# Causal attention: weighted sums moved to the end of each key block, and future probabilities set to zero by GpSimd instead of a mask product on the scores

### What does this kernel compute?

```
x   = L0_attn_x                       # 4 x 2048 x 512, float32
q, k, v = layernorm(x) @ Wq, Wk, Wv   # 16 heads of 32
scores = einsum(q, k) * tril(ones)    # future scores become 0, not -inf
attn   = softmax(scores / sqrt(2048))
x = x + (attn @ v) @ Wo
x = x + ffn(layernorm(x))             # a short "thought" per batch, then a gate on every row
```

### What was edited?

The mask products of the scores go. After ScalarE has made all four heads' probabilities of a diagonal block, GpSimd overwrites the future entries of its 128x128 corner in all four heads with zeros in one operation (`cut_future`), and `tops` and GpSimd's pair sums wait for that. A block has four positions in place of six: the four scores with their side products come first, and then `tops`, and in every second block `bottoms` right behind it. GpSimd's queue takes the cuts of a pair of blocks ahead of the pair's sum; in the first step of a group the cut of block 2 stands ahead of `divide`.

```diff
-POSITIONS = 6
-SCORE_AT = {0: 0, 1: 1, 3: 2, 4: 3}
-TOP_AT, BOTTOM_AT = 2, 5
-TILE_AT, TURN_AT = (0, 1, 3, 4), 3
+POSITIONS = HG
+TILE_AT, TURN_AT = (0, 1, 2, 3), 2
...
+            def cut_future(i, ls, j):
+
+                c = ls % TC
+                w0 = P * (j - RT * c)
+                corner = probs[:, probs_buffer(ls, j), :, w0:w0 + P]
+                pool.wait_ge(probs_ready, HG * (slot_no(i, ls, j) + 1))
+                nc.gpsimd.nop(nofuse=True)
+                pool.affine_select(out=corner, in_=corner, compare_op=ALU.is_ge, fill=0.0, base=0,
+                                   pattern=[[0, HG], [1, P]], channel_multiplier=-1).then_inc(cut_ready, 1)
...
             def add_pair(i, ls, k):
...
-                pool.wait_ge(probs_ready, HG * (slot_no(i, ls, j) + 1))
+                if j >= RT * c:
+                    pool.wait_ge(cut_ready, cuts_no(i, ls, j) + 1)
+                else:
+                    pool.wait_ge(probs_ready, HG * (slot_no(i, ls, j) + 1))
...
                     for k in range(STEP_SLOTS[ls] // 2):
+                        for j in (2 * k, 2 * k + 1):
+                            if j >= RT * c and (c, j) != (0, 2):
+                                cut_future(i, ls, j)
                         add_pair(i, ls, k)
                         if k == 0:
...
+                            if c == 0:
+                                cut_future(i, ls, 2)
                             if has_before:
                                 divide(*before)
...
                 last = nc.tensor.matmul(ps_scores[:, bank, w0:CH], k_stack[0:STACK, par, h, j * P:(j + 1) * P],
-                                        q_stack[0:STACK, c, h, w0:CH], start=True, stop=not masked)
-                if masked:
-                    last = nc.tensor.matmul(ps_scores[:, bank, w0:w0 + P], ident_b[:, :], mask_kq[:, :],
-                                            start=False, stop=True)
+                                        q_stack[0:STACK, c, h, w0:CH], start=True, stop=True)
...
             def tops(i, ls, j):
...
-                pe.wait_ge(probs_ready, HG * (J + 1))
+                if j >= RT * c:
+                    pe.wait_ge(cut_ready, cuts_no(i, ls, j) + 1)
+                else:
+                    pe.wait_ge(probs_ready, HG * (J + 1))
...
                         for at in range(POSITIONS):
-                            if at in SCORE_AT and not ends(i, ls, j):
-                                take_scores(*next_slot(i, ls, j), SCORE_AT[at])
-                            if at == TOP_AT:
-                                tops(i, ls, j)
-                            if at == BOTTOM_AT and j >= 3 and j % 2 == 1:
-                                bottoms(i, ls, j // 2 - 1)
...
+                            if at < HG and not ends(i, ls, j):
+                                take_scores(*next_slot(i, ls, j), at)
                             for u in uses(i, ls, j, at):
                                 use_side(i, u)
+                        tops(i, ls, j)
+                        if j >= 3 and j % 2 == 1:
+                            bottoms(i, ls, j // 2 - 1)
...
```

More of the change, by code:

```diff
@@ L307, in _ @@
             peeled(pe, pair, N)
-POSITIONS = 6
-SCORE_AT = {0: 0, 1: 1, 3: 2, 4: 3}
-TOP_AT, BOTTOM_AT = 2, 5
-TILE_AT, TURN_AT = (0, 1, 3, 4), 3
-READ_BOTTOM, TURN_BOTTOM, INVERT_BOTTOM, SPREAD_INVERSE = (2, 0), (2, 1), (2, 3), (2, 4)
+POSITIONS = HG
+TILE_AT, TURN_AT = (0, 1, 2, 3), 2
+READ_BOTTOM, TURN_BOTTOM, INVERT_BOTTOM, SPREAD_INVERSE = (2, 0), (2, 1), (2, 2), (2, 3)
 SIDE_BANKS = SCORE_BANKS = 3
@@ L472, in pair_no, with cuts_no @@
         return BODY_SLOTS // 2 * i + SLOTS_BEFORE[ls] // 2 + k
+    def cuts_no(i, ls, j):
+        return RT * step_no(i, ls) + j - RT * (ls % TC)
     def kind(i):
@@ L552, in attend @@
         mask_qk = sb("mask_qk", [P, P], BF16)
-        mask_kq = sb("mask_kq", [P, P], BF16)
         ps_scores = pb("ps_scores", [P, SCORE_BANKS, CH])
@@ L562, in attend @@
         v_loaded = [sem(f"v_loaded{p}") for p in range(2)]
-        scores_ready, probs_ready = sem("scores_ready"), sem("probs_ready")
+        scores_ready, probs_ready, cut_ready = sem("scores_ready"), sem("probs_ready"), sem("cut_ready")
         tops_done, pair_summed, bottoms_done = sem("tops_done"), sem("pair_summed"), sem("bottoms_done")
@@ L673, in _ @@
             step(pool.memset(k_stack[QK_ROWS:STACK, 0, :, :].bitcast(F32), 1.0))
-            step(pool.memset(mask_kq[:, :], 0.0))
-            step(pool.affine_select(out=mask_kq[:, :], in_=mask_kq[:, :], compare_op=ALU.is_ge, fill=FAR,
-                                    base=0, pattern=[[1, P]], channel_multiplier=-1))
             picked = later
@@ L920, in body @@
                         for at in range(POSITIONS):
-                            if at in SCORE_AT and not ends(i, ls, j):
-                                exps(*next_slot(i, ls, j), SCORE_AT[at])
+                            if at < HG and not ends(i, ls, j):
+                                exps(*next_slot(i, ls, j), at)
                             for u in uses(i, ls, j, at):
@@ L942, in take_scores @@
                 w0 = max(0, P * (j - RT * c))
-                masked = j >= RT * c
                 if j == 0 and h == 0:
@@ L1044, in body @@
                         for at in range(POSITIONS):
-                            if at in SCORE_AT and not ends(i, ls, j):
-                                take_scores(*next_slot(i, ls, j), SCORE_AT[at])
-                            if at == TOP_AT:
-                                tops(i, ls, j)
-                            if at == BOTTOM_AT and j >= 3 and j % 2 == 1:
-                                bottoms(i, ls, j // 2 - 1)
-                            elif at == BOTTOM_AT and j == 1 and not (isinstance(i, int) and i == 0 and ls == 0):
-                                bottoms(i + (ls - 1) // STEPS_, (ls - 1) % STEPS_, STEP_SLOTS[(ls - 1) % STEPS_] // 2 - 1)
+                            if at < HG and not ends(i, ls, j):
+                                take_scores(*next_slot(i, ls, j), at)
                             for u in uses(i, ls, j, at):
                                 use_side(i, u)
+                        tops(i, ls, j)
+                        if j >= 3 and j % 2 == 1:
+                            bottoms(i, ls, j // 2 - 1)
+                        elif j == 1 and not (isinstance(i, int) and i == 0 and ls == 0):
+                            bottoms(i + (ls - 1) // STEPS_, (ls - 1) % STEPS_, STEP_SLOTS[(ls - 1) % STEPS_] // 2 - 1)
             peeled(pe, body, N)
```

### What does the profiler show before the change?

One profiled execution on the slowest core, in us unless ns is written; L12 is line 12 of the kernel. 1 busy time (PEld: TensorE's weight loads), 2 busy tenths in 40 slices (PEclk: granted clock), 3 DMA queues, 4 the chain that ended last, 5 costly groups with the idle time before them and its releaser, 6 DMA issues. The chain is left out here.

```text
span 3650.2 us, 65236 instructions
## 1 busy us (share of the span) xinstructions
PE 3490.8 (96%) x20716; PEld 2047.6 (56%) x20716; DVE 2223.3 (61%) x4028; ACT 1674.9 (46%) x3281; POOL 1948.7 (53%) x1297
## 2 busy tenths in 40 slices
PE   7999997999999999999999999999999999479997
PEld 6888885445545445445545545554455453158886
DVE  4333334776767666666666766666676663248887
ACT  2222221455555555555555555554555555024443
POOL 0000003466565565656566665665655667049998
PEclk9999997999999999999999999999999999789999
DMA  4545545222313133131322312233131310534452
GB/s 179 190 172 187 184 171 154 54 50 70 77 35 80 42 83 83 31 83 43 83 59 55 77 49 66 54 76 77 31 82 43 82 36 13 180 130 170 176 192 90
DMA packets 213078, 345.61 MB, mean 95 GB/s; under 512 B 19828, under 2 KB 56692, under 8 KB 212264
## 3 DMA queue, kind: packets, MB, share of 16 engines
q1 hardware_dynamic: 212776, 341.76, 31.6%
HBM read 205.37 MB, written 134.23 MB: 93 GB/s over the span
## 5 line engine op out<-in xcount | busy, mean ns | idle before, releaser
L773 DVE TENSOR_REDUCE maxima<-ps_side 128x1 f32<-128x512 f32 (+3 forms) x2560 | 1444.6, 602 | 606.1 <-PE ps_side L970 459.2
L884 ACT ACTIVATE probs<-ps_scores 128x512 f32<-128x512 f32 (+3 forms) x2560 | 1281.3, 532 | 1152.9 <-PE ps_scores L950 628.6
L723 POOL TENSOR_TENSOR probs<-probs 128x2048 f32<-128x2048 f32 (+1 forms) x320 | 1182.6, 3696 | 775.2 <-ACT probs L884 775.2
L950 PE MATMUL ps_scores<-q_stack,k_stack 98*128 98x512 f32 (+3 forms) x2560 | 1064.5, 420 | 21.5 <-issue 16.3
L970 PE MATMUL ps_side<-k_stack,q_stack 96*128 96x512 f32 (+3 forms) x2560 | 1024.6, 405 | 22.7 <-DMA k_stack<-qk_scr 15.4
L950 PEld LDWEIGHTS ps_scores<-q_stack,k_stack 98*128 98x128 f32 x2560 | 490.3, 192 | 746.9 <-ACT probs L884 620.5
L1016 PE MATMUL ps_top<-probs,v_in 128*32 128x512 f32 (+3 forms) x5120 | 600.2, 541 | 4.6 <-DVE top L816 4.1
L970 PEld LDWEIGHTS ps_side<-k_stack,q_stack 96*128 96x128 f32 x2560 | 502.2, 197 | 96.5 <-DVE maxima L773 23.1
L1030 PE MATMUL ps_bottom<-probs,ones 128*32 128x512 f32 (+1 forms) x2560 | 314.2, 563 | 0.1
L147 POOL TENSOR_TENSOR var_eps<-moments,eps 128x4 f32<-128x4 f32 x16 | 3.2, 202 | 497.3 <-DVE moments L166 497.3
L973 PE MATMUL ps_side<-mask_qk,ident_b 128*128 128x128 bf16 x1024 | 239.9, 234 | 0.0
(11 more groups left out here) (166 smaller groups left out, 4053.3 us busy)
## 6 DMA issues: line engine op xcount, KB each, us to landing
qk_scr<-qk_out SPq DMA_DIRECT2D x128, 512.0 KB, 2.8
q_stack<-qk_scr SPq DMA_DIRECT2D x192, 256.0 KB, 4.1
k_stack<-qk_scr SPq DMA_DIRECT2D x192, 256.0 KB, 6.1
x_in<-in_L_attn_x SPq DMA_DIRECT2D x32, 1024.0 KB, 10.0
att_scr<-att_out SPq DMA_DIRECT2D x64, 512.0 KB, 3.1
attT<-att_scr SPq DMA_DIRECT2D x32, 1024.0 KB, 7.9
v_scr<-v_out SPq DMA_DIRECT2D x64, 256.0 KB, 2.0
v_in<-v_scr SPq DMA_DIRECT2D x16, 1024.0 KB, 10.1
```

Source lines behind the costliest of these rows:

```text
L723: pool.tensor_tensor(probs[:, one, :, w0:CH], probs[:, one, :, w0:CH], probs[:, other, :, w0:CH], ALU.add).then_inc(pair_summed, 1)
L773: nc.vector.tensor_reduce(maxima[:, u.step % TC, h, tb, sc + 1:sc + 2], ps_side[:, u.bank, 0:width], AX.X, ALU.max).then_inc(side_read, 1)
L884: nc.scalar.activation(probs[:, probs_buffer(ls, j), h, w0:CH], ps_scores[:, score_bank(ls, j, h), w0:CH], ACT.Exp, scale=SCALE).then_inc( ...
L950: last = nc.tensor.matmul(ps_scores[:, bank, w0:CH], k_stack[0:STACK, par, h, j * P:(j + 1) * P], q_stack[0:STACK, c, h, w0:CH], start=Tru ...
```

### How long did it take before?

| what | value |
|---|---|
| median time of three runs | 3654.21 us (3653.01 to 3654.22) |
| the profiled execution's own time, and its span | 3651.95 us, 3650.2 us |
| TensorE busy, weight loads | 3490.8 us (96%), 2047.6 us (56%) |
| VectorE, ScalarE, GpSimd busy | 2223.3, 1674.9, 1948.7 us (61%, 46%, 53%) |
| score masks on TensorE (L953) | 1024 products, 237.7 us busy, 232 ns each |
| from 500 to 3000 us (nearly all attention): TensorE, GpSimd busy | 2452.64 and 1475.39 of 2500 us |
| the granted clock in that stretch | 0.99 |

### What was expected?

TensorE's stream was taken to set the attention's time: -110 us for masks, -65 for moved sums, +50 for waits on GpSimd, together -125 us, so 3530 us, between 3450 and 3600.

### Did it help?

New time over old: 0.9878, so faster.

The changed kernel takes 3609.48 us (3601.37 to 3616.6) against 3654.22 us: a ratio of 0.9878, 95% interval 0.9852 to 0.9904. It is faster by 45 us, where 125 us were forecast, and lies above the range that was given. The profiled execution of the kernel after took 3615.09 us itself.

The account below looks back on a forecast made before the run.

Parts of the forecast that it names:

- The mask products: In the attention's TensorE stream: 1024 masks at 0.12 us each would leave, 123 us, counted as 110 us saved.
- The length of the waits: In the diagonal blocks: TensorE would wait 2 to 4 us for GpSimd in each of 16 groups, 50 us back.
- a cut: On GpSimd: each of 256 selects over four times 128 columns was estimated at 1 us, outside TensorE's stream.
- The two gains: In TensorE's attention stream: 110 us from masks leaving and about 65 us from moving the sums.
- The new order of a block: In the attention: bottoms directly after tops saves changes into and out of sums, 0.2 us for 320 pairs, about 65 us.

### Why was the prediction too low: the waits were counted, the clock behind them was not?

**The main cause.** The change shortened TensorE's stream in the attention by 184 us, but it also made TensorE wait 60.3 us for GpSimd's cuts (the selects that set future probabilities to zero), and behind most of the longer of these waits its granted clock fell from 1.00 to 0.50. The work not done because of the low clock came to 77.6 us, against 14.2 before. With the waits filled by 192 useless products the kernel took 3569.36 us in place of 3609.48, and the low clock cost 18.7 us. With no cut at all, which leaves out a part of the computation, it took 3504.42 us; with all cuts kept but moved up in GpSimd's queue it took 3508.85 us. So the 105 us between the changed kernel and the one without cuts lie in the order of GpSimd's queue. By the traces about half of them are waits (57 us more idle time) and half are clock (60 us more at the low clock).

**What was right.** TensorE's stream sets the time, so shortening it pays. The mask products were put at 110 us: taken out alone, they gave 97 us. A mask's reported duration of 232 ns would have said 238 us; the distance between the starts of its neighbours gave 0.12 us each, and the run 0.094. The Trainium skill says in "Perfetto Trace Analysis", section "Summary: the profiler window per engine type", that the interval shown for TensorE begins at the prefetch and ends at an estimated end; the trace agrees in so far as the intervals of neighbours overlap by a third or more (0.40 us long, 0.24 us apart). The length of the waits was right too: 2 to 4 us a group were forecast, 3.96 us (0.61 + 0.91 + 2.44) were measured in most groups. That was in part luck. The forecast put them behind a pair sum of 3.463 us and, in a group's first step, two more operations of 1.3 us. The first step's wait is 0.91 us; the longest, of 2.44 us, is in the second step, behind two pair sums of 4.58 us and three operations of 1.3 us. And a cut took 0.634 us, where 1 us had been estimated.

**The step that failed.** It was "so I expect TensorE to wait 2 to 4 us in each of 16 groups: 50 us back". A wait was priced at its own length, and the clock behind it was put at nothing. The waits came to 60.3 us, but with the clock the cuts cost 105 us and not 50. That is 55 us of the 80 us by which the forecast missed. The trace of before already had the warning, at the start of a loop's body:

```profile
1252.88 0.43 PE L950 MATMUL ps_scores<-q_stack,k_stack 98*128 98x384 f32 x1 [3.54 <-issue]
...
1254.33 0.63 PE L999 MATMUL ps_side<-ones,v_later 128*128 128x128 f32 x2
1254.75 0.64 PE L996 MATMUL ps_side<-later,v_in 128*128 128x128 f32 x2
1255.18 0.63 PE L999 MATMUL ps_side<-ones,v_later 128*128 128x128 f32 x2
```

Behind a pause of 3.54 us two products of 128 columns took 0.43 us (1254.75 to 1255.18), where 0.22 is usual. The clock's mean of 0.99 for the attention hid that, because there were so few such places.

**Two smaller misses.** The two gains were put at 175 us together and came to 151 us in the changed kernel without cuts, which is another 24 us of the 80. The new order of a block was put at 65 us; alone it gave 70 us, and the stream behind that 93 us, of which a longer pause at the starts of the loop's bodies (16.3 to 32.3 us in all) took 16 back. And the two gains don't quite add up: 97 and 70 us alone, 151 us together. By the traces 14 us of this are in the stream itself, which was not followed further.

**The clock.** In the changed kernel 25 of the 30 waits of 0.91 and 2.44 us were followed by a fall, or had one in them; the waits of up to 0.61 us had none. A longer wait was not surer to bring one: 13 of the 15 waits of 0.91 us did and 12 of the 15 of 2.44 us, and with some of the cuts moved up 9 of 15 waits of 1.46 us. A wait of 2.43 us at 1433.7 us had no fall behind it, another of 2.44 at 1285.1 had; what decides it was not found. The changed kernel's slower executions are those with the lower clock (3615.09 and 3616.6 us at 0.960 and 0.959, 3601.37 and 3603.86 us at 0.962). Such a spread is not special to it: the kernel before took 3651.86 to 3673.83 us in later executions, at clocks of 0.979 to 0.973. The Trainium skill ("TensorE: Matmul & The Clock Gate", section "HAM oscillation — how this bites in real kernels") tells to keep TensorE's idle gaps below a limit. All the waits for cuts were shorter than that limit (2.45 us at most), and the clock fell with 25 of them; here the measurement decides.

### What carries over to other kernels?

When work moves off the engine that sets the time, look up where its replacement stands in the other engine's queue, not only how long it takes: 256 operations of 0.63 us cost 105 us while a few of them in each group stood behind pair sums, and about 5 us when those were moved ahead. In a stream as full as this one, price a new wait of TensorE of about a microsecond or more at about twice its length (60.3 us of waits came with 60 us at the low clock, and with some of the cuts moved up 28.9 us with 27), and look at the granted clock in slices of a microsecond around it, not at its mean. Where such a wait can't be removed, useless products in it can pay: here 192 of them made the kernel 40 us faster.

### What did the runs show of the hardware that was not expected?

- A wait of 0.91 us in a stream that is otherwise full can halve TensorE's clock for several microseconds (13 of 15 such waits were followed by a fall from 1.00 to 0.50); in the changed kernel the low clock lasted 170.6 us in all in the attention, against 30.7 before. Products of 512 columns then start 0.43 us apart in place of 0.24.
- The pause at the starts of the loop's bodies doubled when `tops` was moved behind all four scores (five pauses, 16.3 us before, 32.3 with the order alone). Nothing that the profile shows released them. Why the order matters there was not tried, so the cause stays open.
- One select over 4 x 128 columns of float32 on GpSimd took 0.634 us, little more than twice the 0.294 us for 128 columns of bf16.
